# Batch-opening query blocks masked on VectorE, and layer norms only for chunks that exist

## The diff under test

For a unit with a block that begins a batch, the score matmuls of that block cover only its own keys (64 or 128 columns of each corner, not 192), the four mask matmuls are gone, and DVE's `merge` is two predicated copies: one over the first blocks of the two heads, whose data is now a constant tile `no_prev` in SBUF (float32, -3e38), and one over the second blocks, from PSUM as before. The constant `first_row` and its memsets are gone. The layer norm of a chunk is issued only if there is such a chunk: the statistics and rows at the ends of chunks 5 and 6, and the transposes, scaling and split in chunk 6, are left out on all four engines.

```diff
-            first_row = sb("first_row", [P, P], BF16)
-            no_prev = sb("no_prev", [P, P], BF16)
+            no_prev = sb("no_prev", [P, P], F32)
...
-                    if i == 5 and c != LAST:
+                    if i == 5 and c + 2 < NC:
                         names += ln_groups
...
+            def starts_batch(c, b):
+
+                return b == 0 and c % CPB == 0
...
-                dve.memset(first_row[:], 0.0)
...
-                            alone = b == 0 and c % CPB == 0
                             for half, hd in QUADRANTS:
                                 r, lo = DH * hd, HALF * half
-                                mm = pe.matmul(dst[lo:lo + HALF, 2 * hd + i, lo:lo + P + HALF],
+                                first = P if starts_batch(c, b) else lo
+                                mm = pe.matmul(dst[lo:lo + HALF, 2 * hd + i, first:lo + P + HALF],
                                                q[r:r + DH, j, b * P + lo:b * P + lo + HALF],
-                                               k[r:r + DH, j, b * P + lo:(b + 1) * P + lo + HALF],
-                                               start=True, stop=True, skip_group_check=alone)
-                            if alone:
-                                for half, hd in QUADRANTS:
-                                    r, lo = DH * hd, HALF * half
-                                    mm = pe.matmul(dst[lo:lo + HALF, 2 * hd, lo:P], first_row[r:r + DH, lo:lo + HALF],
-                                                   no_prev[r:r + DH, lo:P], start=False, stop=True, skip_group_check=True)
+                                               k[r:r + DH, j, b * P + first:(b + 1) * P + lo + HALF],
+                                               start=True, stop=True)
...
-                            if i == 5 and not last:
+                            if i == 5 and c + 2 < NC:
                                 ln_transposes(c, c + 2, "lnT")
...
-                        dve.copy_predicated(sc[:, :, P:], above[:].bitcast(I32).unsqueeze(1).to_broadcast([P, TILES, P]), sc[:, :, 0:P])\
-                           .then_inc(merged, 1)
+                        masks = above[:].bitcast(I32).unsqueeze(1)
+                        if starts_batch(c + h // H, 2 * unit_of(c + h // H, h % H)[1]):
+                            dve.copy_predicated(sc[:, 0:TILES:2, P:], masks.to_broadcast([P, 2, P]), no_prev[:].unsqueeze(1).to_broadcast([P, 2, P]))
+                            dve.copy_predicated(sc[:, 1:TILES:2, P:], masks.to_broadcast([P, 2, P]), sc[:, 1:TILES:2, 0:P]).then_inc(merged, 1)
+                        else:
+                            dve.copy_predicated(sc[:, :, P:], masks.to_broadcast([P, TILES, P]), sc[:, :, 0:P]).then_inc(merged, 1)
...
-                            if i == 10 and not last:
+                            if i == 10 and c + 2 < NC:
                                 ln_high(c, c + 2, "lnT")
...
-                            ln_first(c + 3)
+                            if c + 3 < NC:
+                                ln_first(c + 3)
...
-                            ln_second(c + 3)
+                            if c + 3 < NC:
+                                ln_second(c + 3)
...
-                            if i == 11 and not last:
+                            if i == 11 and c + 2 < NC:
                                 ln_low(c + 2)
...
-                        if not last:
+                        if c + 3 < NC:
                             ln_rstd_of(c + 3)
```

More of the change, by code:

```diff
@@ L410, in small_constants @@
                 dve.memset(empty_row[:, TOKEN].bitcast(I32), int(FAR)).then_inc(rows_made, 1)
-                for r in (0, DH):
-                    dve.memset(first_row[r:r + 1, :], 1.0)
                 dve.memset(no_prev[:], MASKED)
@@ L793, in ln_modulate @@
                             at_least(act, ln_lo, cn)
-                            b = batch(clip(cn))
+                            b = batch(cn)
                             act.activation(h32[:, kd, :], gen[bank][:], ACT.Identity,
@@ L922, in chunk @@
                         route_exp(NC + 1)
-                    def clip(cn):
-                        return cn % NC
                     act.wait_ge(c_loaded, 16 * B)
@@ L951, in attention_vector @@
                     onehot_all, cum_all, pos_all, posc_all, slot_all, drop_all = onehot, cum, pos, posc, slot, drop
-                    def clip(cn):
-                        return cn % NC
                     def ln_first(cn):
-                        norm_stats(dve, clip(cn) * TILES, stats[0], meanvar[0], ln_stat, ln_mv, cn + 1)
+                        norm_stats(dve, cn * TILES, stats[0], meanvar[0], ln_stat, ln_mv, cn + 1)
                     def ln_second(cn):
-                        norm_rows(dve, clip(cn) * TILES, xn, meanvar[0], rstd[0], ln_rstd, ln_xn, cn + 1)
+                        norm_rows(dve, cn * TILES, xn, meanvar[0], rstd[0], ln_rstd, ln_xn, cn + 1)
                     def ln_high(c, cn, label):
```

## The computation

```python
x = L0_attn_x                                  # [2, 2048, 256]
h = layernorm(x) * (1 + ca) + sa               # sa, ca, ga, ... per batch, from silu(c) @ wmod
# attention: 16 heads of 64, window of 128 keys
scores = einsum('bhsd,bhtd->bhst', q, k) * DH ** -0.5
mask = (j >= i - 128 + 1) & (j <= i)           # key j, query i, both within one batch
attn = softmax(where(mask, scores, -max))
x = x + ga * (einsum('bhst,bhtd->bhsd', attn, v) @ Wout)
h = layernorm(x) * (1 + cb) + sb
# ffn: 8 experts, top 2 of a softmax, 640 slots for each expert and choice
x = x + gb * ffn(h)
```

## Where the time went without the edit

| what | value |
|---|---|
| median of 3 runs | 1189.39 us (1189.22 to 1189.66) |
| profiled execution | 1191.19 us, its span 1189.4 us |
| PE busy | 1103.6 us, 93% of the span |
| DVE busy | 772.3 us, 65% |
| ACT busy | 664.5 us, 56% |
| POOL busy | 503.8 us, 42% |
| granted clock of PE, mean | 0.978 |

### Profiler output for the unedited kernel

One profiled execution on the slowest core, in us unless ns is written; L12 is line 12 of the kernel. 1 busy time (PEld: TensorE's weight loads), 2 busy tenths in 40 slices (PEclk: granted clock), 3 DMA queues, 4 the chain that ended last, 5 costly groups with the idle time before them and its releaser, 6 DMA issues.

```text
span 1189.4 us, 25465 instructions
## 1 busy us (share of the span) xinstructions
PE 1103.6 (93%) x9580; PEld 722.7 (61%) x9580; DVE 772.3 (65%) x1699; ACT 664.5 (56%) x1878; POOL 503.8 (42%) x560
## 2 busy tenths in 40 slices
PE   6899999999999999999998874599999999999996
PEld 3355655655655655655656553275858677585865
DVE  6556486586586586585686675376666667575754
ACT  3377566476476476476473653356373746547361
POOL 2134254474364265365355454525243433524342
PEclk9999999999999999999999997699999999999998
DMA  9643000110110011010001021744253444534000
GB/s 330 107 165 131 2 23 20 42 27 20 37 20 28 28 19 37 19 20 31 19 20 35 16 91 34 189 109 93 87 99 116 82 130 114 133 106 84 22 20 9
DMA packets 119627, 80.60 MB, mean 68 GB/s; under 512 B 82770, under 2 KB 110550, under 8 KB 119252
## 3 DMA queue, kind: packets, MB, share of 16 engines
q1 hardware_dynamic: 108756, 57.46, 18.4%
q0 software_dynamic: 10752, 21.54, 6.4%
HBM read 39.49 MB, written 33.78 MB: 62 GB/s over the span
## 4 chain that ended last, share of the span: by engine, by line
PE 76%; DVE 8%; issue 7%; POOL 5%; ACT 3%; DMA 1%; SPq 0%; ACTq 0%; DVEq 0%; POOLq 0%
PE up L1449 18%; PE down L1464 17%; PE gen L548 10%; PE gen L644 6%; PE gen L562 6%; PE score L585 5%; PE pv L621 4%; PE pt L601 4%; PE pv L628 3%; ACT prob L827 2%; POOL probT_split L1242 1%; POOL h L353 1%; DVE prob L995 1%; PE gen L652 1%; POOL probT_split L1244 1%
## 5 line engine op out<-in xcount | busy, mean ns | idle before, releaser
L1449 PE MATMUL up<-xT,w 128*128 128x512 f16 (+1 forms) x1152 | 213.4, 346 | 18.2 <-DMA xT<-slot_inputs 17.0
L1508 ACT ACTIVATE hid<-up,b1T 128x512 f16<-128x512 f32 (+1 forms) x192 | 121.8, 634 | 194.1 <-PE up L1449 185.3
L1464 PE MATMUL down<-w,hid 128*128 128x256 f16 x1920 | 212.2, 273 | 0.0
L1242 POOL TENSOR_SCALAR_AFFINE_SELECT probT_split<-probT 128x512 f32<-128x512 f32 x128 | 97.6, 763 | 258.1 <-ACT probT L835 257.2
L1464 PEld LDWEIGHTS down<-w,hid 128*128 128x128 f16 x1920 | 187.9, 98 | 23.4
L548 PE MATMUL gen<-hT,big 128*128 128x512 f16 x768 | 186.8, 383 | 6.0 <-ACT h L795 3.0
L827 ACT ACTIVATE prob<-score,negmax 128x128 f32<-128x128 f32 x512 | 180.9, 374 | 7.7 <-DVE negmax L987 7.7
L1449 PEld LDWEIGHTS up<-xT,w 128*128 128x128 f16 x1152 | 113.1, 98 | 114.1 <-issue 23.0
L1536 DVE TENSOR_TENSOR hid<-hid 128x512 f16<-128x512 f32 (+1 forms) x192 | 115.1, 606 | 99.9 <-ACT hid L1510 60.0
L1409 POOL DMA_INDIRECT out<-y,tail x80 | 79.8, 998 | 219.9 <-DVE y L1565 204.5
L982 DVE COPY_PREDICATED score<-above,score 128x512 f32<-128x512 int32 x128 | 88.2, 689 | 95.8 <-PE score L585 95.6
(11 more groups left out here) (145 smaller groups left out, 1484.8 us busy)
## 6 DMA issues: line engine op xcount, KB each, us to landing
big<-in_L_ffn_W SPq DMA_DIRECT2D x16, 1024.0 KB
slot_inputs<-empty_row SPq DMA_DIRECT2D x80, 129.5 KB, 2.5
out<-x SPq DMA_DIRECT2D x8, 512.0 KB, 2.9
x<-in_L_attn_x SPq DMA_DIRECT2D x1, 3072.0 KB, 21.7
q<-in_L_attn_Wqkv SPq DMA_DIRECT2D x2, 1024.0 KB, 8.1
kept<-out,tail POOLq DMA_INDIRECT x80
out<-y,tail POOLq DMA_INDIRECT x80
x<-in_L_attn_x SPq DMA_DIRECT2D x2, 512.0 KB, 8.8
```

Of the source, the lines that this page charges most:

```text
L1242: pool.affine_select(out=probT_split[:, h % 2, :, 1], in_=probT[:, h % 2], pattern=[[0, TILES], [1, P]], compare_op=ALU.is_ge, fill=zero, ...
L1449: mm = pe.matmul(bank[:, 0:size], w1[:, par, kd, a, ft * P:(ft + 1) * P], xT[:, par, b * KD + kd, lo:lo + size], start=(i == 0), stop=(i = ...
L1464: mm = pe.matmul(down[n][:, s, :], hid[:, ft, a, t * P:(t + 1) * P], w2[:, par, ft, b, :], start=(i == 0), stop=(i == 3 * FT - 1))
L1508: act.activation(hid[:, ft, 0, lo:lo + size], up[ft % 4][:, 0:size], ACT.Relu, scale=1 / W_SCALE, bias=bias).then_inc(hid_hi, 1)
```

## Timing with the edit

The kernel needs nearly the same time, 0.33% less.

| | median | runs | 
|---|---|---|
| before | 1189.66 us | 1185.33 to 1190.55, 16 runs |
| after | 1185.76 us | 1181.32 to 1186.43, 16 runs |

The ratio is 0.9967 with an interval of 0.9959 to 0.9974: 3.9 us less. A second set of runs gave 1184.62 against 1189.49 us, 0.996 (0.9946 to 0.9974). Two runs of before in the later sets, of 3520.69 and 1907.54 us, were in a slow state and are left out of the ratios. The forecast was 1186.4 us, in a range from 1185.0 to 1188.0. The profiled execution of after took 1186.38 us (span 1184.7), that of before 1191.19 (span 1189.4).

The account below looks back on a forecast made before the run. PE, with 76% of the chain, was taken as the bound, with waits on DVE and POOL. Terms 1.0 - 0.1 + 2.1 = 3.0 us took the median from 1189.39 to 1186.4, range 1185.0 to 1188.0.

Parts of the forecast that it names:

- Scores of a first block: PE's score matmuls: 0.16 us saved a unit, 0.05 from four mask matmuls and 0.11 from two narrowed rounds.
- The first copy waits for POOL: DVE's merge: the copy with mask and data in SBUF waits for POOL's whole instruction, like `normalise`; 2.3 us late in chunk 4.
- Chunk 0: Seven units at 0.16 us give 1.12, less 0.14 for unit 0's longer merge: +1.0 us (+0.2 to +1.5).
- with no wait behind them: Units 2 to 14 of chunk 0: PE meets no later wait, so all seven savings count, 1.12 us.
- Chunk 4: Units 0, 2, 4 gain 0.5 us, later ones nothing; the merge's wait for POOL costs some 0.55: -0.1 (-1.1 to +0.6).
- Chunk 6: Without transposes 1.47 us at step 5, plus the 0.67 us wait at step 12: +2.1 us (0.67 to 2.15).
- The first rival: Chunk 6: the 1.47 us is lost in PE's wait at 592.04, step 8; gain 1.6, 1187.8 us; chance 0.14.
- The ends of chunks 5 and 6: DVE's and POOL's layer norms there lie beside PE's `project_out`, so leaving them out gains 0.
- The slower one: Chunk 4: the merge's waits for POOL, 6.8 us, all reach PE; 3.2 us slower, 1192.6 us; chance 0.05.
- the second: The first merge copy does not wait for POOL; chunk 4 gives +0.4, total gain 3.5, 1185.9 us; chance 0.20.
- the third: Narrow score matmuls are no faster, as corners wait for weights; gain 1.9, 1187.5 us; chance 0.14.
- The ffn only moves forward: The ffn after the chunks merely starts earlier, its first matmul 3 us; no term of its own.

Follow-up runs that it names:

- a third kernel: Only first blocks changed (narrow scores, no mask matmuls, two copies), all layer norms kept as before: 1187.19 us against 1189.35, ratio 0.9982; again 1185.92 against 1188.68.

## Afterwards

### Why the prediction was right or wrong

- **Scores of a first block: right.** 0.70 us a unit (forecast 0.71): 0.06 for the mask (forecast 0.05) and 0.11 for two rounds of 64 columns (forecast 0.11).
- **The first copy waits for POOL: right,** by the row of `normalise` against that of the old copy. It ends 0.29 us behind POOL's whole instruction. The Trainium skill (GPSIMD Engine Reference, Specifications) says that these accesses contend; its "SBUF — State Buffer", section "SBUF: two separate sides", says that the lock is exclusive and held for the whole instruction. The trace agrees with both: 2620 ns with the data in SBUF, at most 430 with it in PSUM.
- **Chunk 0, "with no wait behind them": wrong.** I looked only at the waits that before has the earlier trace rows. A wait that PE just fails to meet does not show there. With PE faster, a new one appears at step 12; PE, DVE and POOL in after:

```profile
95.87 2.12 POOL L1228 TENSOR_TENSOR hT<-h,hT 128x1024 f16<-128x1024 f32 x1
...
97.29 1.25 DVE L988 TENSOR_TENSOR prob<-prob,rinv 128x512 f32<-128x512 f32 x1
...
98.46 0.68 DVE L1001 TENSOR_TENSOR attn<-pv,attn 128x512 f16<-128x512 f32 x1
...
99.35 0.65 PE L616 MATMUL pv<-probT_split,v 128*64 128x256 f32 x4 [0.38 <-POOL probT_split L1237]
```

  PE's wait ends 0.21 us behind `attn_low` (99.14), which is late because `normalise` stood behind `ln_low` until 97.99. Between the marks of chunks 0 and 1, five faster units (0.85 us) give 0.51. What units 2 and 4 give in front can't be told: that stretch varies by some tenths of a microsecond between executions of one kernel, with the granted clock at the start (0.85 and 0.99 from 60 to 68 us in two profiles of before).
- **Chunk 4: the mechanism right, the size off.** Units 0, 2 and 4 gave 0.43 to 0.50 (forecast 0.5), units 6 to 14 nothing. The wait for POOL was put at 0.55 us in PE's time and is 0.17; only with `ln_low` moved away is it 0.58. The term is +0.3, not -0.1.
- **Chunk 6: right.** The 1.47 us and the wait at step 12 were forecast as 2.14 together; 2.20 came. The first rival, that the 1.47 us is lost at step 8, fell: the wait there is 0.60 as before and comes 2.4 us earlier.
- **The ends of chunks 5 and 6: right,** 0.
- **The other rivals.** The slower one fell with the 0.17 us, the second with the copy of 2620 ns, the third with the 0.11 us of the columns.
- **What was missed behind step 14 of chunk 6.** The forecast had no term there. About 0.3 us of a wait went, and 0.9 to 1.4 us of a low clock that both profiles of before show.
- **"The ffn only moves forward": not quite.** Chunk 7's mark came 4.65 us earlier, the ffn's first matmul 3.31. But that passage takes 99.17 and 100.97 us in the two profiles of before alone, so this difference can't be put down to the change.

Up to step 14 of chunk 6 the trace shows 3.14 us (619.07 to 615.93) where 3.0 were forecast, because a chunk 0 taken too high and a chunk 4 taken too low cancel; that this sum came out is luck. Over the stretches that repeat it is 0.51 + 0.43 - 0.14 + 2.20 = 3.0, and about 1.4 more at the end of chunk 6. Start, passage and ffn vary by up to 1.9 us each between the two profiles of before, so the 3.9 us of the median agrees with this 4.4 within what they leave open. The median came near the forecast although 1.4 us of it had no term there: that too is partly luck.

### What to carry to other kernels

A wait that isn't in the trace may lie just behind: before counting PE's savings as free, compare when each buffer comes free with when PE asks for it, not only the waits that show. Where a DVE instruction with two SBUF operands is longer than its kin, look which POOL instruction it spans; moving that one to where DVE waits for PE gave 4.6 us here, about as much as the whole change. Small changes are measured between marks in the trace: up to step 14 of chunk 6 these stretches repeat within 0.03 us, while the median carries stretches that vary by up to 1.9 us between two profiles of one kernel.

### What the hardware showed that I had not expected

- The wait of a predicated copy for POOL, itself forecast, cost PE 0.17 us in one kernel and 0.58 in another, which differs in the place of one POOL instruction.
- TensorE's granted clock fell to 1.2 GHz behind a wait of only 1.46 us in both profiles of before and in the one of before with `ln_low` moved, and not in the two profiles of a third kernel with the same wait. Why is open.
- PE's six waits put down to POOL's split L1237 were not the split's: five went, and the sixth became shorter, when another POOL instruction was moved off DVE's `normalise`.
